# Graph attention over an 8192 x 8192 adjacency: loads of 256 rows by 1024 columns in place of 512 rows by 512, and four compare buffers

## What was changed

A load takes 256 rows by 1024 columns, so a unit holds one half (q) of two neighbouring slabs; each line of a DMA is 4 KB instead of 2 KB, and one DMA brings the 1 MB that two brought. Unit u gives mask u; both packs of a pair read both masks of the pair, and a mask buffer is free when both packs have read it (`packs_of`). The compare buffers go from two to four in the area `x_sign`; the packed words that lay there move to the area of the old values (`words`), where six slots serve from step 20 on, and two slots of their own before that. ACT makes three masks ahead of the first group instead of two.

```diff
--- before.py
+++ after.py
@@ -32,17 +32,19 @@
     SLABS = NC // SC
     RING = 4
     MB = 4
-    KB = 6
+    KB = 2
+    KL = 6
     TB = 4
     DB = 4
     SIDE_BITS = (0x01010101, 0x02020202)
     STEEP = 1e30
-    IB = 2
+    IB = 4
     PB = 4
     AHEAD = 2
     PACK_LEAD = 4
     NORM_LEAD = 6
     FIRST_DMA = 32
+    FIRST_LONG = 20
     PACK_RAMP, NORM_RAMP = SLABS + 4, SLABS + 5
     C1 = D + 1
     CW = D + 2
@@ -62,17 +64,12 @@
 
 
         slabs = sb("slabs", [P, RING * SLAB], I32)
-        slab = [slabs[:, k * SLAB:(k + 1) * SLAB].rearrange("p (q h m) -> p q h m", q=2, h=2) for k in range(RING)]
+        slab = [slabs[:, k * SLAB:(k + 1) * SLAB].rearrange("p (h m) -> p h m", h=2) for k in range(RING)]
         mask_bytes = [sb(f"mask{k}", [P, SLAB], U8) for k in range(MB)]
-        mask = [m[:, :].rearrange("p (q m h) -> p q h m", q=2, h=2) for m in mask_bytes]
-        mask_ints = [m[:, :].bitcast(I32).rearrange("p (q w) -> p q w", q=2) for m in mask_bytes]
-        x_sign = sb("x_sign", [P, XR * GROUP], F32)
-        x_ints = x_sign[:, :].bitcast(I32)
+        mask = [m[:, :].rearrange("p (m h) -> p h m", h=2) for m in mask_bytes]
+        mask_ints = [m[:, :].bitcast(I32).rearrange("p (s w) -> p s w", s=2) for m in mask_bytes]
         W8 = SLAB // 8
-        assert 4 * IB * SLAB // 16 + (KB - 2) * W8 <= XR * GROUP
-        packed = [sb(f"packed{k}", [P, W8], I32)[:, :] for k in range(2)]
-        packed += [x_ints[:, IB * SLAB // 4 + k * W8:IB * SLAB // 4 + (k + 1) * W8] for k in range(KB - 2)]
-        packed_words = [m.bitcast(F16) for m in packed]
+        packed = [sb(f"packed{k}", [P, W8], I32)[:, :] for k in range(KB)]
         values = sb("values", [P, NC * 4 * C1], F16)
 
 
@@ -108,6 +105,8 @@
         ones = sb("ones", [P, P], F32)
         s_cols = [sb(f"s_cols{k}", [P, RB], F32) for k in range(2)]
 
+        x_sign = sb("x_sign", [P, XR * GROUP], F32)
+        assert IB * SLAB <= 4 * XR * GROUP
         x_nat = [x_sign[:, k * GROUP:(k + 1) * GROUP].rearrange("p (r d) -> p r d", r=RB) for k in range(XR)]
         above = [x_sign[:, :].bitcast(U8)[:, k * SLAB:(k + 1) * SLAB] for k in range(IB)]
         above_words = [x_sign[:, :].bitcast(I32)[:, k * W4:(k + 1) * W4] for k in range(IB)]
@@ -126,7 +125,8 @@
         scratch = sb("scratch", [P, 2 * RB * C1 + 6 * GROUP], F32)
         assert 2 * PB * W4 <= 2 * RB * C1 + 6 * GROUP
         first_words = scratch[:, :].bitcast(I32)
-        assert 2 * PB * W4 + DB * W8 <= NC * CW
+        assert 2 * PB * W4 + (DB + KL) * W8 <= NC * CW
+        packed += [words[:, 2 * PB * W4 + (DB + k) * W8:2 * PB * W4 + (DB + k + 1) * W8] for k in range(KL)]
         swung_words = [words[:, 2 * PB * W4 + k * W8:2 * PB * W4 + (k + 1) * W8] for k in range(DB)]
 
 
@@ -183,8 +183,16 @@
             else:
                 eng.wait_ge(psT_ready, pe_turns(n))
 
-        def up_to(n, lead, ramp):
-            return min(NG * SLABS, n + 1 + min(lead, AHEAD + max(0, n - ramp)))
+        def pack_slot(n):
+            return n % KB if n < FIRST_LONG else KB + (n - FIRST_LONG) % KL
+
+        def pack_slot_used_by(n):
+            if n < FIRST_LONG:
+                return n - KB
+            return n - KL if n >= FIRST_LONG + KL else -1
+
+        def up_to(n, first, lead, ramp):
+            return min(NG * SLABS, n + 1 + min(lead, first + max(0, n - ramp)))
 
         acc = [ps(f"acc{r}", [P, 512], F32) for r in range(RB)]
         p_xt = [psT[2 * k][:, :] for k in range(2)]
@@ -267,11 +275,13 @@
             eng.wait_ge(narrow_ready, 1)
             return eng.value_load(narrow[0:1, 0:1], min_val=0, max_val=1)
 
-        def load_slab(eng, n):
-            g, m, k = n // SLABS, n % SLABS, n % RING
-            for q in range(2):
-                eng.dma_start(slab[k][:, q, :, :], adj_pairs[:, 2 * g + q, :, m * SC * P:(m + 1) * SC * P]
-                              ).then_inc(slab_landed[k], 16)
+        def load_rows(eng, u):
+            g, d, q, k = u // SLABS, u % SLABS // 2, u % 2, u % RING
+            eng.dma_start(slab[k], adj_pairs[:, 2 * g + q, :, d * 2 * SC * P:(d + 1) * 2 * SC * P]
+                          ).then_inc(slab_landed[k], 16)
+
+        def packs_of(u):
+            return 2 * (u // 2) + 2
 
         block = ctx.enter_context(nc.Block())
 
@@ -289,7 +299,7 @@
                     load_x(b, k, False)
 
             for n in range(RING):
-                load_slab(sp, n)
+                load_rows(sp, n)
             with sp.If(path_of(sp) == 1):
                 sp.wait_ge(low_parts, VQ)
                 sp.wait_ge(wt_ready, 3)
@@ -299,11 +309,11 @@
                         if uses > 1:
                             sp.wait_ge(neg_ready, n - 2 * DB + 1)
                         sp.wait_ge(pack_ready, n + 1)
-                        sp.dma_start_transpose(swung[slot], packed_words[n % KB]).then_inc(swung_landed[slot], 16)
+                        sp.dma_start_transpose(swung[slot], packed[pack_slot(n)].bitcast(F16)).then_inc(swung_landed[slot], 16)
             with sp.Else():
                 for k in range(RING):
-                    sp.wait_ge(slab_landed[k], 32)
-                sp.wait_ge(mask_ready, AHEAD)
+                    sp.wait_ge(slab_landed[k], 16)
+                sp.wait_ge(mask_ready, AHEAD + 1)
                 sp.dma_start(adj_row, adj_rows[:, 0, :]).then_inc(row_landed, 16)
                 with sp.Fori(1, NC) as i:
                     sp.wait_ge(scores_ready, i)
@@ -433,18 +443,18 @@
             keep_s(NG - 2, 0)
             keep_s(NG - 1, 1)
 
-            def normalize(n):
-
-                act.wait_ge(slab_landed[n % RING], 32 * (n // RING + 1))
-                if n >= MB:
-                    act.wait_ge(pack_ready, n - MB + 1)
-                nc.scalar.activation(mask[n % MB], slab[n % RING], ACT.Sign).then_inc(mask_ready, 1)
-
-            def load_next(n):
-
-                if n + RING < NG * SLABS:
-                    act.wait_ge(mask_ready, n + 1)
-                    load_slab(act, n + RING)
+            def normalize(u):
+
+                act.wait_ge(slab_landed[u % RING], 16 * (u // RING + 1))
+                if u >= MB:
+                    act.wait_ge(pack_ready, packs_of(u - MB))
+                nc.scalar.activation(mask[u % MB], slab[u % RING], ACT.Sign).then_inc(mask_ready, 1)
+
+            def load_next(u):
+
+                if u + RING < NG * SLABS:
+                    act.wait_ge(mask_ready, u + 1)
+                    load_rows(act, u + RING)
 
             for m in range(AHEAD):
                 normalize(m)
@@ -452,6 +462,7 @@
             act.wait_ge(bias_ready, 2)
             nc.scalar.activation(q1[:, :], neg_t[:, :], ACT.Exp, bias=stat[:, T_NEG], scale=-1.0).then_inc(q_ready, 1)
             nc.scalar.activation(q2[:, :], neg_t[:, :], ACT.Exp, bias=stat[:, T_NEG_LEAK], scale=-LEAK).then_inc(q_ready, 1)
+            normalize(AHEAD)
 
             def factors():
 
@@ -526,7 +537,7 @@
                         store(g - 1)
                     compare(g, m, g * SLABS + m)
                     n = g * SLABS + m
-                    for i in range(up_to(n - 1, NORM_LEAD, NORM_RAMP), up_to(n, NORM_LEAD, NORM_RAMP)):
+                    for i in range(up_to(n - 1, AHEAD + 1, NORM_LEAD, NORM_RAMP), up_to(n, AHEAD + 1, NORM_LEAD, NORM_RAMP)):
                         normalize(i)
                         load_next(i - 1)
 
@@ -551,7 +562,8 @@
                     act.dma_start(out_rows[:, g * RB + r:g * RB + r + 2, :], y_out[:, r:r + 2, :]).then_inc(out_stored, 16)
 
             with act.If(path_of(act) == 1):
-                load_next(0)
+                for u in range(AHEAD):
+                    load_next(u)
                 group(0, True)
                 for g in range(1, NG):
                     group(g, False)
@@ -659,11 +671,11 @@
 
             def pack(n):
 
-                dve.wait_ge(mask_ready, n + 1)
-                if n >= KB:
-                    wait_turned(dve, n - KB)
-                low, high = mask_ints[n % MB][:, 0, :], mask_ints[n % MB][:, 1, :]
-                nc.vector.scalar_tensor_tensor(packed[n % KB], high, 1, low, ALU.logical_shift_left,
+                dve.wait_ge(mask_ready, packs_of(n))
+                if pack_slot_used_by(n) >= 0:
+                    wait_turned(dve, pack_slot_used_by(n))
+                low, high = (mask_ints[(n // 2 * 2 + q) % MB][:, n % 2, :] for q in range(2))
+                nc.vector.scalar_tensor_tensor(packed[pack_slot(n)], high, 1, low, ALU.logical_shift_left,
                                                ALU.bitwise_or).then_inc(pack_ready, 1)
 
             def compare(g, c0, m):
@@ -738,7 +750,7 @@
                         compare(g, (m + 1) * SC, m + 1)
                     elif not last:
                         compare(g + 1, 0, 0)
-                    for i in range(up_to(n - 1, PACK_LEAD, PACK_RAMP), up_to(n, PACK_LEAD, PACK_RAMP)):
```

(3 more changed lines are left out.)

## The program it belongs to

```python
def reference(x, adj, W, a):
    Wh = x @ W
    e = (Wh @ a[:D, 0])[:, None] + (Wh @ a[D:, 0])[None, :]
    e = where(e > 0, e, 0.2 * e)
    e = where(adj > 0, e, -9e15)
    h = elu(softmax(e, axis=1) @ Wh)
    return layernorm(x + h)          # eps 1e-5
```

## Where the time went without the edit

| | before |
|---|---|
| median of 3 runs | 1086.85 us (1084.15 to 1087.19) |
| profiled execution: time, span | 1080.76 us, 1078.9 us |
| mean granted clock of PE | 0.988 |
| PE busy | 1025.2 us (95%) |
| ACT busy | 900.6 us (83%) |
| DVE busy | 820.7 us (76%) |
| slab loads | 512 DMAs of 512.0 KB |

### One profiled run, no edit

One profiled execution on the slowest core, in us unless ns is written; L12 is line 12 of the kernel. 1 busy time (PEld: TensorE's weight loads), 2 busy tenths in 40 slices (PEclk: granted clock), 3 DMA queues, 4 the chain that ended last, 5 costly groups with the idle time before them and its releaser, 6 DMA issues.

```text
span 1078.9 us, 32560 instructions
## 1 busy us (share of the span) xinstructions
PE 1025.2 (95%) x13251; PEld 965.3 (89%) x13251; DVE 820.7 (76%) x2273; ACT 900.6 (83%) x1078; POOL 179.6 (17%) x195
## 2 busy tenths in 40 slices
PE   8878889999999999999999999999999999999994
PEld 8868789999998999999999989999999999999993
DVE  4799977777877878786877777777777777687773
ACT  6779889888988888898988888898888889788831
POOL 0320012120212112021211212021211201121120
PEclk9989999999999999999999999999999999999997
DMA  5856789999999999999999999999999999999900
GB/s 150 275 181 228 251 282 377 298 305 298 299 287 315 297 259 336 310 283 318 303 294 321 261 316 307 297 296 296 302 268 333 289 313 318 295 264 319 261 22 22
DMA packets 226116, 297.89 MB, mean 276 GB/s; under 512 B 70192, under 2 KB 94896, under 8 KB 225968
## 3 DMA queue, kind: packets, MB, share of 16 engines
q10 hardware_dynamic: 154416, 272.73, 83.1%
q1 hardware_dynamic: 71552, 23.08, 11.2%
HBM read 276.89 MB, written 4.19 MB: 261 GB/s over the span
## 4 chain that ended last, share of the span: by engine, by line
PE 59%; ACT 4%; DMA 3%; issue 2%; DVE 2%; ACTq 1%; DVEq 0%; POOLq 0%; POOL 0%
PE acc L962 30%; PE acc L959 27%; DMA slabs<-in_adj_dram 3%; ACT x_sign L475 2%; PE psT L936 2%; ACTq L273 1%; ACT mask L441 1%; DVE shared L685 1%; ACT scratch L494 0%; DVE scratch L701 0%; ACT rest_part L494 0%; POOLq L53 0%; DVE scratch L809 0%; DVE scratch L817 0%; DVE scratch L832 0%
## 5 line engine op out<-in xcount | busy, mean ns | idle before, releaser
L962 PE MATMUL acc<-values,shared 128*128 128x129 f16 x7680 | 890.1, 222 | 0.0
L959 PE MATMUL acc<-values,shared 128*128 128x258 f16 x3840 | 888.4, 273 | 0.0
L962 PEld LDWEIGHTS acc<-values,shared 128*128 128x128 fp8e4 x7680 | 749.5, 98 | 50.7
L441 ACT ACTIVATE mask<-slabs 128x2048 uint8<-128x2048 int32 x256 | 486.0, 1900 | 34.9 <-DVE x_sign L666 20.5
L475 ACT ACTIVATE x_sign<-s_row,steep_t 128x512 uint8<-128x512 f32 x512 | 339.9, 711 | 98.5 <-DVE shared L685 84.3
L959 PEld LDWEIGHTS acc<-values,shared 128*128 128x128 fp8e4 x3840 | 377.6, 98 | 0.0
L672 DVE TENSOR_SCALAR x_sign<-s_row,neg_t 128x512 uint8<-128x512 f32 x512 | 271.0, 570 | 0.0
L685 DVE SCALAR_TENSOR_TENSOR shared<-psT,x_sign 128x256 int32<-128x256 int32 x256 | 96.9, 420 | 169.8 <-PE psT L936 168.1
L365 POOL TENSOR_TENSOR scratch<-mean_wh,empty 128x512 f32<-128x512 f32 x15 | 15.6, 1040 | 492.8 <-DVE rden L715 492.8
L693 DVE SCALAR_TENSOR_TENSOR shared<-psT,shared 128x256 int32<-128x256 int32 x256 | 95.5, 413 | 0.0
L685 DVE SCALAR_TENSOR_TENSOR shared<-shared,x_sign 128x256 int32<-128x256 int32 x224 | 86.7, 427 | 1.0
(11 more groups left out here) (96 smaller groups left out, 543.4 us busy)
## 6 DMA issues: line engine op xcount, KB each, us to landing
slabs<-in_adj_dram ACTq DMA_DIRECT2D x504, 512.0 KB, 7.0
x_sign<-in_x_dram SPq DMA_DIRECT2D x16, 256.0 KB, 2.9
slabs<-in_adj_dram SPq DMA_DIRECT2D x8, 512.0 KB, 7.9
scratch<-in_x_dram ACTq DMA_DIRECT2D x16, 256.0 KB, 8.6
out_dram<-scratch ACTq DMA_DIRECT2D x15, 256.0 KB, 7.3
shared<-x_sign SPq DMA_TRANSPOSE x75, 7.9
shared<-packed SPq DMA_TRANSPOSE x37, 7.4
out_dram<-scratch ACTq DMA_DIRECT2D x2, 128.0 KB, 1.9
```

Source lines behind the costliest of these rows:

```text
L441: nc.scalar.activation(mask[n % MB], slab[n % RING], ACT.Sign).then_inc(mask_ready, 1)
L959: mm(acc[r][:, 0:2 * C1], pos[:, at:at + P], values_of[:, 0:2, :], start=start, stop=False, skip_group_check=True)
L962: ins = mm(acc[r][:, 2 * C1:3 * C1], neg[:, at:at + P], values_of[:, k, :], start=False, stop=stop and k == 3, skip_group_check=True)
```

## Timing with the edit

Slower: a run takes 10.7% more time than it did.

The changed kernel takes 1202.24 us (median of 4 runs, 1196.68 to 1207.13), the kernel before 1085.5 us on the same chip (also 4 runs): a ratio of 1.1072 (95% interval 1.1035 to 1.1108). The forecast was 1117 us.

A forecast was written before the change was run, and what follows sets the result against it. The prediction took the kernel to be bound by PE, which waits for little, where the change acts. It added 32 us for 14 boundaries and subtracted 2 us: 1086.85 + 32 - 2 = about 1117 us, range 1098 to 1127.

The forecast's parts named there:

- the small parts of the change: ACT before a compare: four compare buffers remove its wait for the split; perhaps 1 us reaches PE at the first boundary.
- The chain at a group's start: ACT's mask 8 waits for pack 5 instead of pack 4, delaying evacuation and PE 2.3 us at 14 boundaries: +32 us.
- it starts 2.3 us later, and PE with it: At each group's boundary: evacuation starts at 511.5 instead of 509.20, and PE, with nothing to make that up, follows.
- half as many issues and pieces twice as long bring 1 to 2 us: Slab loads: fewer issues and longer pieces reduce ACT's wait for loads, 3.3 us in the run, gaining 1 to 2 us.
- The strongest way to the other side: At group starts: pack 5 does not hold the chain, PE's 0.86 us wait vanishes, about 1075 us; chance of faster 0.12.

The follow-up runs named there:

- the run with the old loads and own waits: The changed kernel with the loads and masks of the kernel before, each mask waiting only for its own pack and each pack for its own mask: 1077.94 us, ratio 0.9923.

## Looking back

### Why the prediction was wrong

The direction was right and the size was not: 1117 us was forecast, at most 1127, and 1202.24 us measured. The main cause of the slowdown is the coupling of the masks in pairs: with four mask buffers a mask must wait until both packs of an older pair are done. With the loads of the kernel before and nothing but these waits and the small parts of the change, the kernel took 1144.25 us; with the waits taken out as well, 1077.94 us. That is 66.3 us. The other 58 us (1144.25 to 1202.24) appeared only where two things met: a load that these waits hold back, and a load that is one DMA of 1 MB in pieces of 4 KB. With each load issued ahead of the next mask the changed kernel took 1141.8 us; with late issues, but each load as two DMAs in pieces of 2 KB, 1142.81 us. Either takes the whole 58 us away. The small parts of the change give 8.6 us back, so that 66.3 + 58.0 - 8.6 = 115.7 us stand against the 116.7 us measured (1085.5 to 1202.24).

- **The chain at a group's start was right for the waits alone, but it isn't what held the changed kernel.** The prediction said that at the start of each group of 512 rows ACT's mask 8 would wait until DVE had done pack 5 instead of pack 4, that the evacuation (ACT's copy of the old sums) would come 4.83 us after that pack, and PE 2.3 us later than before. With the pair's waits on the old loads the evacuation came 4.84 us after the mask could start, and PE waited 3.4 us per group in place of 0.94: 2.5 us more, 47.5 - 13.2 = 34.3 us in all against the 32 us forecast. In the changed kernel itself mask 8 waited for its slab and not for the pack at 13 of 14 group starts, and PE waited 7.9 us per group (110.6 / 14).
- **The step "it starts 2.3 us later, and PE with it" left out PE's clock.** In the kernel before, PE's pause of about 0.9 us left the granted clock at 1.00 through the steady state. With pauses of 3.4 us it fell to 0.50 (1.2 in place of 2.4 GHz) at each group's start, and PE's busy time rose from 1021.7 to 1051.5 us between the kernel without and the one with the pair's waits: 29.8 us, almost as much as the pauses themselves. The prediction's sum has no such term. The Trainium skill ("TensorE: Matmul & The Clock Gate", section "HAM oscillation — how this bites in real kernels") tells of such a clock that falls in each wait of a loop, and prices it at half of the time spent throttled. An estimate by that page, with the mean clocks of 0.96 over 1140.4 us and 0.991 over 1074.5 us: the time at half clock grew by 2 x (45.6 - 9.7) = 72 us, and the price is about 36 us; the trace agrees roughly, with 29.8 us. For the changed kernel the same estimate gives 61 us (2 x (73.5 - 12.9) = 121 us at half clock), and the trace differs, with 27.9 us more busy time: there part of the low clock falls into the pause itself, as from 700 to 703.8 us, where it costs nothing.
- **The term "half as many issues and pieces twice as long bring 1 to 2 us" had the wrong sign.** It was taken from ACT's wait for slabs in the kernel before, 3.3 us in all, as if that wait could only fall. It rose to 88.7 us. The prediction drew the pair's wait for mask 8 alone. The mask behind the evacuation waits as well: it needs pack 7 of the group in place of pack 6, and so starts 9.7 us after the evacuation (702.64 to 712.33) in place of 5.1 us (509.20 to 514.33 in the kernel before). Behind that mask in ACT's stream stands the issue of a load whose slot has long been free (9.6 us late in the group shown). At the next group's start masks ahead of the evacuation wait for their slabs, up to 3.5 us each, and PE waits 7.9 us per group in place of 3.4. With nothing changed but the issue, moved ahead of the mask, ACT's wait for slabs was 8.9 us, and the time fell by 60 us. The stop of the DMA engines behind a group's start (share 0.16, 0.00 and 0.26 in three windows of 2 us) isn't the cause by itself: it stands in the run with the early issue too (0.03, 0.17 and 0.28).
- **The late issue alone wasn't enough either.** With the old loads and the pair's waits the load was as late (9.4 us), and ACT waited only 4.2 us for slabs in all. With late issues the kernel took 1142.81 us with two DMAs of 2 KB pieces, 1177.03 us with two DMAs of 4 KB pieces, and 1202.24 us with one of 4 KB pieces. Why the ring recovers with the one form and not with the other stays open. The Trainium skill ("DMA: Bandwidth & Descriptors", section "Bandwidth") advises to batch DMAs to 1 MB or more, from measurements of transfers that GpSimd issued. By that, the 1 MB loads should be no worse than the old ones. The times here agree only where the loads are issued early, with 1141.8 us against 1144.25 us for the old loads; with late issues the 1 MB loads took 1202.24 us.
- **The small parts of the change bring something.** Without the waits of the pair and without the new loads, four compare buffers, the new place of the packed words and the third early mask together took the kernel to 0.9923 (0.9896 to 0.9949) of its time, 8.6 us, where the prediction gave them at most 1 us. The first evacuation begins at 133.57 us in place of 136.94. Which of the three does it wasn't tried.
- **The strongest way to the other side** was that pack 5 would not hold the chain and that the wait at each group's start would vanish. PE's wait grew instead, to 3.4 us per group with the pair's waits on the old loads and to 7.9 us in the changed kernel.

What stays open: with six mask buffers in place of four (and two compare buffers), so with no mask waiting for a pack of a pair, the kernel with the new loads still took 1114.98 us, 28 us over the kernel before; seven of fourteen groups run long, with ACT waiting for slabs and DVE for words transposed by DMA. Why they come late there, and whether the early issue would cure that too, wasn't tried. Nor was the mask's wait separated from the pack's wait; the trace of the changed kernel shows 157.6 us of masks waiting for packs and 1.2 us of the reverse.

### What to carry to other kernels

When a buffer's unit is changed so that two consumers must be done with it, draw the chain again at the place where the bound engine already waits, and then look at everything that stands behind the new wait in the same engine's stream: a DMA issue behind a waiting instruction is held with it, and should stand ahead. Here that cost 60 us with loads of 1 MB in one DMA. A short wait of TensorE that recurs can cost twice, once as idle time and once as work at half clock, so put the clock into the sum as soon as a pause becomes longer than those that the profile shows at full clock. A wait that is small in the profile before isn't a bound on what a change of its source can cost.

### What the runs showed of the hardware

Pauses of PE of 0.9 us, once per 61 us, left the granted clock at full speed in all of the steady state, and so did pauses of up to 1.8 us in the run with the old loads and own waits. Pauses of 3.4 us (mean), once per 66 us, brought it to half at each of the 14 group starts of the run with the old loads and the pair's waits, and took 29.8 us of PE time. At half clock PE began 16 matmuls in 2 us, at full clock 29 to 31.

Loads of 1 MB in pieces of 4 KB landed in 9.5 us (median) where they were issued late, and in 7.0 us where each was issued as soon as its slot was free. Loads of 512 KB in pieces of 2 KB landed in 7.3 to 7.4 us with the same late issues. So neither the form of the load nor the moment of its issue made the latency alone.
